# Expert tiles with their transposes, turns and evictions moved to later or earlier steps

**Profiler page.** The page is one execution under the profiler, slowest core; times in us unless marked ns, Lnnn a source line. Parts: engine busy times, 40 slices in busy tenths (PEclk is TensorE's granted clock), DMA queues, the critical chain, the costliest instruction groups (busy, mean ns, idle before and its releaser), DMA issues.

```text
span 1174.9 us, 16002 instructions
## 1 busy us (share of the span) xinstructions
PE 1106.6 (94%) x4938; PEld 901.6 (77%) x4939; DVE 622.8 (53%) x650; ACT 471.2 (40%) x569; POOL 280.7 (24%) x325
## 2 busy tenths in 40 slices
PE   8999999999996998887998979889999999999998
PEld 7888888888884776665777767678888888888887
DVE  5656555356745656555555565434555443733453
ACT  6656555432223454454444454433322222312220
POOL 1000000000045445344445455104100320031140
PEclk9999999999998899888899989999999999999999
DMA  9767565413458467576496655457345642765245
GB/s 352 281 231 281 218 242 202 154 57 132 179 197 253 168 213 253 201 251 218 174 374 239 209 204 206 161 193 284 134 122 218 215 161 74 221 256 200 107 145 213
DMA packets 46386, 240.63 MB, mean 205 GB/s; under 512 B 6354, under 2 KB 12626, under 8 KB 36434
## 3 DMA queue, kind: packets, MB, share of 16 engines
q1 hardware_dynamic: 20434, 154.15, 36.6%
q0 software_dynamic: 19008, 62.41, 15.7%
q10 hardware_dynamic: 6912, 23.66, 5.4%
HBM read 200.87 MB, written 43.52 MB: 208 GB/s over the span
## 4 chain that ended last, share of the span: by engine, by line
PE 76%; issue 7%; ACT 5%; ACTq 4%; DVE 4%; DMA 2%; DVEq 1%; POOL 1%; POOLq 0%
PE bank L514 24%; PE bank L516 24%; PE bank L515 24%; ACTq L256 2%; DVE tile_f L1321 2%; DMA h_in<-h_dram,idx_h 2%; ACT w_split_sb L783 1%; ACT y_out L783 1%; PE bank L535 1%; PE bank L527 1%; ACT wd_split_sb L783 1%; DVE w_split_sb L1039 1%; ACTq L915 1%; PE bank L713 1%; ACT e_aT L783 1%
## 5 line engine op out<-in xcount | busy, mean ns | idle before, releaser
L1039 DVE TENSOR_TENSOR w_split_sb<-raw,w_split_sb 128x2048 fp32r<-128x2048 f32 (+3 forms) x152 | 258.8, 1727 | 88.8 <-ACT w_split_sb L783 87.8
L783 ACT ACTIVATE w_split_sb<-raw 128x2048 fp32r<-128x2048 f32 (+3 forms) x152 | 217.6, 1458 | 73.0 <-PE bank L516 59.4
L457 POOL DMA_INDIRECT h_in<-h_dram,idx_h x156 | 185.7, 1191 | 68.8 <-issue 36.7
L514 PE MATMUL bank<-hT_hi,w_split_sb 128*128 128x512 f32 x512 | 199.8, 390 | 0.9 <-ACT y_out L783 0.9
L515 PE MATMUL bank<-hT_lo,w_split_sb 128*128 128x512 f32 x512 | 199.2, 389 | 0.0
L516 PE MATMUL bank<-hT_hi,w_split_sb 128*128 128x512 f32 x512 | 199.2, 389 | 0.0
L514 PE MATMUL bank<-w_split_sb,tile_hT 128*128 (+1 forms) x312 | 137.0, 439 | 24.4 <-issue 24.3
L515 PE MATMUL bank<-w_split_sb,tile_hT 128*128 (+1 forms) x312 | 132.2, 424 | 0.0
L516 PE MATMUL bank<-w_split_sb,tile_hT 128*128 (+1 forms) x312 | 131.9, 423 | 0.0
L514 PEld LDWEIGHTS bank<-hT_hi,w_split_sb 128*128 128x128 f32 x512 | 96.1, 188 | 21.1 <-issue 1.3
L516 PEld LDWEIGHTS bank<-hT_hi,w_split_sb 128*128 128x128 f32 x512 | 96.1, 188 | 20.1
(11 more groups left out here) (152 smaller groups left out, 1456.8 us busy)
## 6 DMA issues: line engine op xcount, KB each, us to landing
raw<-sh_gu_w SPq DMA_DIRECT2D x16, 2048.0 KB, 9.0
raw<-exp_gu_w SPq DMA_DIRECT2D x16, 2048.0 KB, 8.7
raw<-cond_w SPq DMA_DIRECT2D x14, 2048.0 KB, 8.5
y_dram<-y_out ACTq DMA_DIRECT2D x39, 512.0 KB, 3.4
raw<-sh_down_w SPq DMA_DIRECT2D x8, 2048.0 KB, 7.7
raw<-exp_down_w SPq DMA_DIRECT2D x16, 1024.0 KB, 7.5
h_dram<-h_blk POOLq DMA_DIRECT2D x16, 512.0 KB, 6.5
x_raw_sb<-xT SPq DMA_DIRECT2D x7, 1024.0 KB, 9.6
```

The costliest lines, as they stand in the source:

```text
L457: nc.gpsimd.indirect_dma_start(out=h_in[par][:, i, :], out_offset=None, in_=h_blocks, in_offset=bass.IndirectOffsetOnAxis(ap=idx_h[par][:, ...
L514: nc.tensor.matmul(dst, lhs[0], rhs[0], start=first, stop=False)
L783: return nc.scalar.activation(dst, src, ACT.Copy)
L1039: return nc.vector.tensor_tensor(dst, src, hi.bitcast(F32), ALU.subtract)
```

**Old kernel.**

- median of 3 runs: 1173.32 us (1171.38 to 1176.87)
- profiled execution, span: 1176.8 us, 1174.9 us
- TensorE / VectorE / ScalarE / GpSimd busy: 94% / 53% / 40% / 24% of the span
- `e_act` products (L1339): 39, the first starts at 359.2 us, the last at 774.5 us
- gate-up matmuls of the tiles (L514, L515, L516): mean 439, 424 and 423 ns
- down matmuls of the tiles: mean 389 ns
- granted TensorE clock, 480 to 520 us: 0.83
- granted TensorE clock, 800 us to the end: 1.00

**Reference program.**

```python
w = weight[adapter_ids]
h = jnp.einsum('bsi,boi->bso', x, w)
...
g_s, u_s = jnp.split(x2 @ shared_w_gate_up.T, 2, axis=-1)          # inner size 1024
shared_out = jax.nn.silu(g_s) * u_s @ shared_w_down.T
probs = jax.nn.softmax(x2 @ gate_w.T, axis=-1)                     # 16 experts, top 2
...
gu = jnp.einsum('th,eih->eti', x2, w_gate_up)                      # inner size 256
g, u = jnp.split(gu, 2, axis=-1)
out_e = jnp.einsum('eti,ehi->eth', jax.nn.silu(g) * u, w_down)
moe_out = jnp.einsum('eth,te->th', out_e, combine)
return x + moe_out + shared_out
```

**Modification.** TensorE's transposes of tile s-1 go into gate-up of tile s, after three of its eight products. VectorE turns tile s+2 after the product of step s, in place of tile s+1 at the beginning; ScalarE splits tile s+1 before it evicts the transposes, and evicts y of tile s-2 at the beginning of a step in place of tile s-1 at its end. The gathers are issued one tile earlier. The load of the first transposed quarter for the shared expert moves from SyncE early in the stage to ScalarE four steps before its end, and VectorE turns it one step later (`turn_hT`). Two pairs of tiles are taken out of the loops of ScalarE.

```diff
@@ TensorE
-            def gate_up_tile(s, par, e1, odd, hT_of=None):
+            def gate_up_tile(s, par, e1, odd, hT_of=None, between=None):
...
                 for k in range(KT):
+                    if k == 3 and between:
+                        between()
...
-                gate_up_tile(s, par, e1, odd)
+                gate_up_tile(s, par, e1, odd, between=lambda: transpose_act(s - 1, 1 - par))
                 down_tile(s - 1, 1 - par, e1_before, odd_before)
-                transpose_act(s, par)
...
-            transpose_act(0, 0)
...
-            shared_half(0, POST, 0, 0)
+            shared_half(0, POST, 0, 0, between=lambda: transpose_act(2 * run + 2, 0))
@@ ScalarE, tile_step
-                act_hi(s - 1, 1 - par)
+                if y_count is not None:
+                    y_evict(s - 2, par, y_count)
+                    y_send(s - 2, par)
                 if not last:
                     act.wait_ge(gu_mm, s + 2)
                     tile_hi(s + 1, 1 - par, tile_hT[1 - par])
+                act_hi(s - 1, 1 - par)
...
-                y_evict(s - 1, 1 - par, y_count)
-                y_send(s - 1, 1 - par)
@@ ScalarE, its loop
-            with act.Fori(0, PAIRS) as i:
-                with act.If(run > i):
-                    tile_step(2 * i + 1, 1, i + 1)
-                    tile_step(2 * i + 2, 0, i + 1)
-            tile_step(2 * run + 1, 1, run + 1, split_hT=True)
-            tile_step(2 * run + 2, 0, run + 1, last=True)
+            tile_step(1, 1, None)
+            tile_step(2, 0, 1)
+            with act.Fori(0, PAIRS - 2) as i:
+                with act.If(but2 > i):
+                    tile_step(2 * i + 3, 1, i + 1)
+                    tile_step(2 * i + 4, 0, i + 2)
+            for m in range(QM):
+                act.wait_ge(rows_out[m], 16)
+            load_hT(act, 0)
+            tile_step(2 * but2 + 3, 1, but2 + 1)
+            tile_step(2 * but2 + 4, 0, but2 + 2)
+            tile_step(2 * but2 + 5, 1, but2 + 2, split_hT=True)
+            tile_step(2 * but2 + 6, 0, but2 + 3, last=True)
+            y_evict(2 * run + 1, 1, run + 1)
+            y_send(2 * run + 1, 1)
@@ VectorE, tile_step
-            def tile_step(s, par, count, last=False, split_hT=False):
+            def tile_step(s, par, count, last=False, split_hT=False, turn_hT=False):
...
+                if not last:
+                    tile_lo(s + 1, 1 - par, tile_hT[1 - par])
                 act_lo(s - 1, 1 - par)
-                if not last:
-                    tile_turn(1 - par, count)
-                    tile_lo(s + 1, 1 - par, tile_hT[1 - par])
...
+                if turn_hT:
+                    hT_turn_parts(16, (0, 1))
+                mul_tile(s, par)
+                if count is not None:
+                    tile_turn(par, count)
+                if turn_hT:
+                    hT_turn_parts(16, (2, 3))
...
-            hT_turn_parts(16, range(4))
@@ GpSimd
-            with pool.Fori(0, PAIRS) as i:
-                with pool.If(run > i):
-                    for par in range(2):
-                        gather_h(2 * i + 2 + par, par)
-            gather_h(2 * run + 2, 0)
+            with pool.Fori(0, PAIRS) as i:
+                with pool.If(run > i):
+                    gather_h(2 * i + 3, 1, i + 1)
+                    gather_h(2 * i + 4, 0, i + 2)
```

More of the change, by code:

```diff
@@ L54, in adaln_ffn_kernel @@
     PAIRS = (TILES - 3) // 2
+    MIN_PAIRS = (TOPK * TOKENS // P - 2) // 2
     CH = KT * HALF
@@ L265, in load_meta, with pairs_but_two, load_hT @@
             return out_v
-        def pairs_to_run(engine):
-            return engine.value_load(meta[0:1, 0, 3:4], min_val=1, max_val=PAIRS)
+        def pairs_but_two(engine):
+            return engine.value_load(meta[0:1, 0, 3:4], min_val=MIN_PAIRS - 2, max_val=PAIRS - 2)
+        h_quarters = h_dram.rearrange("(q i t) (j c) -> q j t i c", q=QUARTERS, t=32, j=BLOCKS)
+        def load_hT(engine, qq):
+            for j in range(BLOCKS):
+                engine.dma_start(q_blk[32 * j:32 * (j + 1), :, :],
+                                 h_quarters[bass.ds(qq, 1), j, :, :, :].rearrange("o t i c -> (o t) i c")).then_inc(hT_in[j], 16)
         UPQ = 2 * QM
@@ L331, in _ @@
             sp.wait_ge(routed, 1)
-            run = pairs_to_run(sp)
+            but2 = pairs_but_two(sp)
+            run = but2 + 2
             def loads_and_fill(f):
@@ L341, in loads_and_fill @@
                         sp.dma_start(y_dram[bass.ds((2 * i + 3) * P, 2 * P), :], x_rows[0:2 * P, :]).then_inc(y_fill, 16)
[L343 to L356, removed]
+            with sp.Fori(0, FILL) as f:
                 loads_and_fill(f)
@@ L371, in _ @@
                 sp.wait_ge(su_mm, FB * qq + FB)
-                load_hT(qq)
+                load_hT(sp, qq)
                 shared_chunks(POST + SH_CHUNKS * qq)
@@ L431, in _, with store_rows @@
                 cond_stores(q)
-            def store_rows(src, dst, row0, count):
-                for m in range(QM):
+            def store_rows(src, dst, row0, count, which=range(QM)):
+                for m in which:
                     wait(d_ev, count + QM + m + 3)
@@ L450, in _, with gather_h @@
             h_blocks = h_dram.rearrange("t (j c) -> (t j) c", j=BLOCKS)
-            def gather_h(s, par):
-                wait(e_turned, s + 1)
+            def gather_h(s, par, landed):
+                if landed is not None:
+                    wait(h_gather[par], 16 * BLOCKS * landed)
                 nc.gpsimd.tensor_copy(idx_h[par][:, :], small["row_idx"][:, bass.ds(s, 1), :].rearrange("p o i -> p (o i)")).then_inc(idx_ready, 1)
                 wait(idx_ready, s + 1)
+                wait(e_turned, s + 1)
                 for i in range(BLOCKS):
@@ L459, in gather_h @@
                         in_offset=bass.IndirectOffsetOnAxis(ap=idx_h[par][:, i:i + 1], axis=0)).then_inc(h_gather[par], 16)
-            gather_h(0, 0)
-            gather_h(1, 1)
-            store_rows(rows_q3, acc_dram, 0, 0)
+            gather_h(0, 0, None)
+            gather_h(1, 1, None)
+            store_rows(rows_q3, acc_dram, 0, 0, (0, 1))
+            gather_h(2, 0, 1)
+            store_rows(rows_q3, acc_dram, 0, 0, (2, 3))
             wait(routed, 1)
-            run = pairs_to_run(pool)
+            but2 = pairs_but_two(pool)
+            run = but2 + 2
             with pool.Fori(0, PAIRS) as i:
                 with pool.If(run > i):
-                    for par in range(2):
-                        gather_h(2 * i + 2 + par, par)
-            gather_h(2 * run + 2, 0)
+                    gather_h(2 * i + 3, 1, i + 1)
+                    gather_h(2 * i + 4, 0, i + 2)
             def fetch(t, m, base, base_row, dst, count):
@@ L590, in _, with shared_half @@
                 cond_quarter(q)
-            def shared_half(half, c, par, fb):
+            def shared_half(half, c, par, fb, between=None):
                 pe.wait_ge(w_split, c + 3)
                 for k in range(KT):
+                    if k == 3 and between:
+                        between()
                     c0 = half * HALF // 2 + fb * P
@@ L727, in _ @@
             pe.wait_ge(routed, 1)
-            run = pairs_to_run(pe)
+            but2 = pairs_but_two(pe)
+            run = but2 + 2
             gate_up_tile(0, 0, 1, 0, tile0_hT)
-            transpose_act(0, 0)
             with pe.Fori(0, PAIRS) as i:
@@ L966, in _ @@
             act.wait_ge(d_mm, 2 * QM)
-            expert_gu_hi(2 * CH, 2, (0, 1))
             tile_hi(1, 1, tile_hT[1])
+            expert_gu_hi(2 * CH, 2, (0, 1, 2))
             silu_tile(0, 0)
-            expert_gu_hi(2 * CH, 2, (2, 3))
-            run = pairs_to_run(act)
-            with act.Fori(0, PAIRS) as i:
-                with act.If(run > i):
-                    tile_step(2 * i + 1, 1, i + 1)
-                    tile_step(2 * i + 2, 0, i + 1)
-            tile_step(2 * run + 1, 1, run + 1, split_hT=True)
-            tile_step(2 * run + 2, 0, run + 1, last=True)
+            expert_gu_hi(2 * CH, 2, (3,))
+            but2 = pairs_but_two(act)
+            run = but2 + 2
+            tile_step(1, 1, None)
[13 more added lines that the diff above has]
+            y_send(2 * run + 1, 1)
             act_hi(2 * run + 2, 0)
@@ L1219, in route_meta @@
                 step(nc.vector.memset(m[:, :, 3], 0.0))
-                step(nc.vector.tensor_scalar(m[:, 0:1, 3], rt["end"][0:1, EXPERTS - 1:EXPERTS], -2.0, None, ALU.add))
+                step(nc.vector.tensor_scalar(m[:, 0:1, 3], rt["end"][0:1, EXPERTS - 1:EXPERTS], -6.0, None, ALU.add))
                 step(nc.vector.tensor_tensor(cmp[:, :, :], tiles.to_broadcast(se), rt["end"][0:1, :].unsqueeze(1).to_broadcast(se), ALU.is_ge))
@@ L1366, in tile_step @@
                         expert_gu_lo(2 * CH - odd * (2 * CH), 4 * e1, (0, 1))
-                if split_hT:
[L1368 to L1373, removed]
+                if turn_hT:
[5 more added lines that the diff above has]
```

(27 more changed lines are left out.)

**Predicted.** TensorE was taken to bound the expert stage: 415.3 us against about 327, an excess near 89 us (34.2 waits, 24.3 issue gaps, about 30 clock). Two thirds, 59 us, returning gave 1114 us, 8 in 10 between 1090 and 1143.

**After the run.** Faster: a run takes 7.4% less time than it did.

The changed kernel takes 1087.2 us (1086.65 to 1087.48, four runs) against 1172.84 us before: a ratio of 0.926, with an interval of 0.924 to 0.929. That is 85.6 us less, and faster than the range of the prediction.

The account below looks back on a forecast made before the run.

Parts of the forecast that it names:

- The bound: Expert stage: TensorE sets the pace; at 8.6 us a tile, 38 steps would need about 327 us.
- the excess: Expert stage: near 89 us above TensorE's full rate, from activation waits, issue gaps ahead of gate-up and lower clock.
- the slow clock: TensorE's matmul groups behind a pair of gaps start 1.28 us apart instead of 0.70, about 30 us on the stage.
- not all 89 us come back; I count two thirds, 59 us: Expert stage: ScalarE and VectorE, each some 16 us per two new-expert tiles against TensorE's 17.2, limit the gain to 59 us.
- closer weight loads: Expert stage: weight loads follow closer after the change, one reason for a partial gain; no size of its own.
- a crowded end of the stage: Last steps of the expert stage: the turn of the first quarter now crowds them; no size of its own.
- The cause that the prediction put first: TensorE's transposes stood where their wait stops everything; moving them gives activations about 2 us more.
- the chain over the turn: ScalarE and VectorE no longer begin a step with the chain from transposes over turn to split; no separate size.
- The way to a slower kernel: ScalarE evicts y and splits before the transposes, holding down 1 us or more every step; near 1185 us; slower 0.04.

**Why the prediction was wrong in size.**

**What the change did.** In the kernel before, the activations of a tile came about 2.1 us after the down products behind which TensorE wanted to transpose them, in steps that split weights of another expert (19 waits, 1.8 us in the mean and most of them near 2). That one lateness cost three things: TensorE's wait (34.2 us over the stage), the issue gaps behind it (24.3 us, in which TensorE's own order has the reads of the tile's expert from the table), and matmuls at a lower clock behind these gaps. Three moves took it away: VectorE no longer turns the next tile ahead of its splits, ScalarE no longer ends a step with the store of y, and TensorE's transposes come later; the first two are enough in the middle of the stage. There the changed kernel has no lateness left: from 400 to 640 us TensorE is busy 240.00 of 240 us at a granted clock of 1.00, against 209.77 us at 0.91, and over the whole stage a tile step takes 8.63 us in place of 10.93 us. The stage gives 87.4 us, the kernel 85.6 us.

**The bound was right, in part by luck.** The prediction put the floor of the 38 steps at about 327 us and the excess at 89 us, from the distance of matmul starts at full clock. The steps now take 327.9 us. But the floor was a little high and the ends of the stage were not in it: in the middle of the stage a step takes 8.40 us (1086 starts in 240 us, 38 a tile), which would be 319 us for 38 steps, and slower steps at the ends add the other 9 us. Two of the three terms of the excess were read from waits (34.2 and 24.3 us) and went to 0 and 0.8 us. The third, the slow clock, was put at about 30 us, where the means quoted for it give 37 us. Counted by starts it is some 24 us, an estimate: between the first and the last activation product of the kernel before, 118 matmul starts are 0.42 to 0.44 us apart in place of 0.227 us, against 7 in the changed kernel.

**The step that failed: "not all 89 us come back; I count two thirds, 59 us".** That step took ScalarE and VectorE to have some 16 us of work and table reads for two tiles with a new expert, close to the 17.2 us of TensorE, named closer weight loads and a crowded end of the stage beside it, and kept 30 us back for all of this. The term was mis-sized: it added the reads of the table to the work, as if they always stood in the open. In the trace after the change ScalarE is busy 154.09 of 240 us and VectorE 170.68, which is 10.8 and 11.9 us for two steps of 8.40 us (in a pair of steps with a new expert the durations add up to about 11.9 and 13.6 us), and TensorE waits for neither. With one more copy of 1.06 us in every tile ScalarE was busy 176.32 of 240 us and TensorE still had no idle time there; that kernel took 1093.15 us, and most of the 6 us it lost lay at the two ends of the stage. In the 6 us is also a mask on the expert's numbers from the table, which every kernel of the experiments carries and the changed kernel does not. No run added work to VectorE. ScalarE waited 3.1 us in all for weights of gate and up, and TensorE is idle 5.8 us at the crowded end, between 640 and 730 us. So the 30 us were not owed: of the 89 us, 87.4 came back.

**Why the reads no longer cost.** In the kernel before, ScalarE ended a step with the eviction of y and its store, and the store waits for the eviction; the reads for the next step came only then, with nothing left to run. These are the two waits of ScalarE that the trace before shows between 355 and 780 us, for the turn and behind the store:

```profile
ACT tile_hT L783 <- DVE tile_f L1321: 73.2, 38, 11.2
ACT e_aT L783 <- issue: 65.1, 28, 3.7
```

The second is the read's gap: 65.1 us in 28 places before ScalarE's next copy. With only the eviction put back to the end of the step, 74.3 us in 35 gaps come back and the kernel takes 1105.3 us, 18 us more than the changed one (12 us more than a kernel with the same mask and one more copy). With the eviction moved, such gaps are gone, in two ways. In steps that end with copies of weights the read runs under the copies. In the others it runs while ScalarE waits for TensorE's down products, which the eviction at the beginning of a step needs anyway: 45.3 us in 46 waits of its evictions. The Trainium skill's page Perfetto Trace Analysis, section Sequencer Loop, says that a sequencer pushes engine instructions into a queue and starts control instructions itself. The traces agree: behind the store the read stands in the open, in gaps of 2.3 us before the change, and behind copies that are still queued it leaves no gap.

**The cause that the prediction put first was not the decisive one.** It argued first from the place of the transposes, then from the chain over the turn, and gave the store of y no part in the gain. With everything changed but the place of the transposes the kernel takes 1095.48 us: 78 of the 86 us are there, TensorE is busy 239.94 of 240 us in the middle of the stage, and the waits for the activations are 1.4 us. The early turn and the late eviction together carry the steady part of the gain; the new place adds 2 to 8 us, most of them at the ends of the stage (up to 6 of the 8 us can be the mask, which the kernel with the old place has). The place is not without effect either: moved alone it gives 50 us (1123.38 us), the late eviction alone 48 us (1126.87 us), the early turn alone 56 us (1119.58 us, each against runs of the kernel before on the same chip).

**Why three parts worth 50 us each give 86 together.** Each of them moves the activations and the transposes apart by something near the lateness of 2.1 us: three products of the next gate-up are 2.0 us (three times 0.68), ScalarE's gap ahead of its next copy was 2.3 us (65.1 us in 28), its wait for the turn 1.9 us (73.2 us in 38 steps before the change, 6.1 us in 3 after). That they overlap in this way is worked out from these numbers; the runs show the sum. Any one part removes most of the price of the slow clock as well: with any one part alone the granted clock from 400 to 640 us is 0.99 or 1.00 in place of 0.91, though TensorE is still idle 11 to 18 of the 240 us, and the starts at the lower level fall from 118 in the stage to 12 with the transposes, 16 with the turn and 22 with the eviction. The first of the three matmuls of a gate-up group falls from a mean of 439 ns to 404 to 414 ns. What the second part adds is the rest of the gaps: 6.6 us idle with the transposes and the turn, 0.1 us with the turn and the eviction.

**The way to a slower kernel did not come.** The prediction named ScalarE's eviction and split ahead of the transposes holding down in every step. Down waited 4.5 us in all, in three places. Its 1185 us do not follow from the 1 us a step that it named either: 38 steps make 38 us, less than the 59 us that were to be given back.

**What is open.** TensorE is idle for 5.8 us from 640 to 730 us in the changed kernel. The load of the first transposed quarter is issued from ScalarE there, and one wait of 2.3 us for the split of the transposes follows it; that the load is the cause was not tried. The slow clock's own price was counted from starts and not measured alone; that any one part restores most of it is what the runs show. The earlier turn was tried only together with the earlier gathers, the new order of the splits and the later load of the first quarter; the mask was not run alone; and transposes and eviction without the turn were not tried.

**What to carry to other kernels.**

Where an in-order engine waits just before it reads registers for the next block, look for the read in the gap: 34.2 us of waits came with 24.3 us of issue gaps and a granted clock of 0.91, and removing some 2 us of lateness a step returned all three. Do not end a step with a store that waits on the engine's own work when the next step begins with a read: end it with copies, or let the read run ahead of a wait that has to be met anyway. When an engine's load is estimated, sum its busy time alone and see from its gaps whether the reads stand in the open, before holding back a part of the gain for it.

**What the runs showed of the hardware that was not expected.**

A granted clock of 0.91 over 240 us came with TensorE idle 30.2 us in pairs of gaps such as 2.1 and 1.8 us; 17.8 us of idle time in the same stretch, with the later eviction alone, left 0.99, and 12.8 us, with the transposes alone, left 1.00. Small gaps in nearly every step left the clock alone here, but they cost more than the idle time that the trace shows: with the earlier turn alone TensorE started 90 instructions fewer in these 240 us than in the changed kernel, 20 us at 0.227 us, for 11.1 us of idle time.

The read of the table did not always take the same time. In the changed kernel each of ScalarE's 38 reads of eight values took 0.54 to 0.57 us; in the kernel before they took 0.55 to 2.3 us, and TensorE's, mostly 0.59 us, took 1.6 to 1.9 us in six gaps behind the transposes. What makes a read longer was not tried.

At the lower of the two clock levels matmuls started 0.427 us apart (three in 1.28 us), at the higher 0.227 us (three in 0.68 us). The Trainium skill's page TensorE: Matmul & The Clock Gate, section "Wait — 56ns, not 53.3ns?", gives 426.7 and 215.7 ns from start to start for 512 columns, which these matmuls move, at 1.2 and 2.4 GHz; the first agrees with these traces, the second is 11 ns short of what they show.
